# Cross-attention similarities moved into the layers' aside, a tensor clamp, and turned queries and keys issued ahead of the projections

### Which function is being tuned?

```python
# full attention (1024 x 1024 per sequence)
sim = cos(theta_q) @ cos(theta_k).T + sin(theta_q) @ sin(theta_k).T
out = softmax(sim / sqrt(128)) @ V
att = out @ Wo.T + bo
# a layer, local attention
q, k = rotary_xpos(l2norm(q) * qs, l2norm(k) * ksc)   # l2norm divides by max(norm, 1e-12)
o = softmax(mask(q_window @ k_two_windows.T)) @ v_two_windows
x = x + o @ wo;  x = x + mlp(layernorm(shift(x)))
```

### Which lines change?

Before, similarities and weighted values were a stretch of their own, in two halves of 512 queries with exponentials of all keys held in `big`. Now they are a generator and the first 33 steps of the aside, ahead of block0 (in the last batch they are the whole aside). They work in quarters of 256 queries; the exponentials of a quarter lie in the buffers of `r_c` and `z_c`, the results in `top` and `aa`, and PSUM banks 6 and 7 are used. The closing of a batch and two copies stand alone between batches. In slots 0, 8 and 9 the aside is pulled eight times, in the others five times. In a slot TensorE turns tile n-1 before it projects tile n, and ScalarE copies the turned queries and keys before it squares. The clamp of the sums of squares is a tensor-tensor maximum against a constant tile `least` (1e-24).

```diff
         v_c = sb("v_c", [P, T])
-        r_c = sb("r_c", [P, T])
-        z_c = sb("z_c", [P, T])
+        rz = sb("rz", [P, 2 * T])
+        r_c, z_c = rz[:, 0:T], rz[:, T:2 * T]
+        p_att = rz[:, :].rearrange("p (k n) -> p k n", k=NT)
...
 
-        out_tt, gate_c, o_tt = as_t(work[:, 0:T]), work[:, T:2 * T], as_t(work[:, 2 * T:3 * T])
-        att_c = work[:, 3 * T:4 * T]
+        out_tt, gate_c = as_t(work[:, 0:T]), work[:, T:2 * T]
+        o_tt, att_c = as_t(top), aa[:, 0:T]
         mean_c = sb("mean_c", [P, 1])
...
+        def pulls(n, place):
+
+            return (2, 2, 2, 2)[place] if n in (0, 8, 9) else (1, 1, 1, 2)[place]
+
         shifted, copied, copied2 = sig("shifted"), sig("copied"), sig("copied2")
...
 
-            def similarities(b, after):
+            def similarities(b):
 
                 pe.wait_ge(trig.sem, trig.at(b, 4))
-                for n in range(2 * NT):
-                    c, kt = n // NT, n % NT
-                    if n == 2:
-                        pe.wait_ge(y_done.sem, y_done.at(b * LAYERS, 0))
-                    if n == NT and after:
-                        finish(b)
-                    if n >= 4:
-                        pe.wait_ge(sim_exp.sem, sim_exp.at(b, n - 3))
-                    for f, (kf, qf) in enumerate([(e_b, e_a), (v_c, k_c)]):
-                        last = mm(ps[:, (n + 2) % 4, :], kf[:, kt * P:(kt + 1) * P], qf[:, c * HALF:(c + 1) * HALF],
-                                  start=(f == 0), stop=(f == 1))
-                    last.then_inc(sim_ps.sem, 1)
-
-            def middle_part(b, aside):
                 pe.wait_ge(va_sb.sem, va_sb.at(b, 1))
-                pe.wait_ge(out_done.sem, out_done.at(b, 0))
-                for m in range(NT):
-                    pe.wait_ge(sim_exp.sem, sim_exp.at(b, NT if m < NT // 2 else 2 * NT))
-                    if m >= 2:
-                        pe.wait_ge(pv_sb.sem, pv_sb.at(b, m - 1))
-                    for kt in range(NT):
-                        last = mm(ps[:, 4 + m % 2, 0:D + 1], p_att[:, kt, m * P:(m + 1) * P], v_att[:, kt, :],
-                                  start=(kt == 0), stop=(kt == NT - 1))
-                    last.then_inc(pv_ps.sem, 1)
-                    next(aside, None)
+                for q in range(4):
+                    for j in range(4):
+                        if j >= 2:
+                            pe.wait_ge(sim_exp.sem, sim_exp.at(b, 4 * q + j - 1))
+                        elif q:
+                            pe.wait_ge(pv_sb.sem, pv_sb.at(b, 2 * q + j - 1))
+                        for kt in (2 * j, 2 * j + 1):
+                            for f, (kf, qf) in enumerate([(e_b, e_a), (v_c, k_c)]):
+                                last = mm(ps[:, 6 + j % 2, kt % 2 * QUARTER:(kt % 2 + 1) * QUARTER], kf[:, kt * P:(kt + 1) * P],
+                                          qf[:, q * QUARTER:(q + 1) * QUARTER], start=(f == 0), stop=(f == 1))
+                        last.then_inc(sim_ps.sem, 1)
+                        yield
+                    yield
+                    for m in range(2):
+                        pe.wait_ge(sim_exp.sem, sim_exp.at(b, 4 * q + 4))
+                        for kt in range(NT):
+                            last = mm(ps[:, 6 + m, 0:D + 1], p_att[:, kt, m * P:(m + 1) * P], v_att[:, kt, :],
+                                      start=(kt == 0), stop=(kt == NT - 1))
+                        last.then_inc(pv_ps.sem, 1)
+                        yield
+                yield
                 pe.wait_ge(pv_sb.sem, pv_sb.at(b, NT))
-                turn8(0, lambda i: o_tt[:, i, :]).then_inc(at_ps.sem, 1)
+                turn8(6, lambda i: o_tt[:, i, :]).then_inc(at_ps.sem, 1)
+                yield
+                yield
                 pe.wait_ge(at_sb.sem, at_sb.at(b, 1))
-                two(4, w("ao"), att_c).then_inc(ao_ps.sem, 1)
+                two(6, w("ao"), att_c).then_inc(ao_ps.sem, 1)
+                yield
+                yield
+                pe.wait_ge(ao_sb.sem, ao_sb.at(b, 1))
...
                 for n in range(SLOTS):
-                    if n < NT:
-                        project(n)
-                    next(aside, None)
                     if 1 <= n <= NT:
                         turn_qk(n - 1)
                         if n >= 2:
                             pe.wait_ge(s_sub.sem, s_sub.at(li, n - 1))
                         mask_bank(n - 1, 3)
+                    if n < NT:
+                        project(n)
+                    for _ in range(pulls(n, 0)):
+                        next(aside, None)
                     if n < NT:
                         if n:
                             pe.wait_ge(qk_sb.sem, qk_sb.at(li, 2 * n - 1))
...
             def batch(b, aside):
-                middle_part(b, aside)
                 for l in range(LAYERS):
                     layer_part(b * LAYERS + l, b, l, aside)
                 for _ in aside:
                     pass
+                finish(b + 1)
...
             for _ in block0(0):
                 next(rotary, None)
             pe.wait_ge(tab_sb.sem, 4 * LAYERS)
-            similarities(0, after=False)
             with pe.Fori(0, B - 1) as b:
-                batch(b, block0(b + 1))
-                similarities(b + 1, after=True)
-            batch(B - 1, iter(()))
-            finish(B)
+                batch(b, itertools.chain(similarities(b), block0(b + 1)))
+            batch(B - 1, similarities(B - 1))
...
-            def similarities(b, after):
-                if after:
-                    finish(b)
-
-                for n in range(2 * NT):
-                    c, kt = n // NT, n % NT
-                    act.wait_ge(sim_ps.sem, sim_ps.at(b, n + 1))
-                    fn(p_att[:, kt, c * HALF:(c + 1) * HALF], ps[:, (n + 2) % 4, :], ACT.Exp, scale=D ** -0.5).then_inc(sim_exp.sem, 1)
+            def similarities(b):
+                for q in range(4):
+                    for j in range(4):
+                        yield
+                        act.wait_ge(sim_ps.sem, sim_ps.at(b, 4 * q + j + 1))
+                        fn(p_att[:, 2 * j:2 * j + 2, :], ps[:, 6 + j % 2, :].rearrange("p (k n) -> p k n", k=2), ACT.Exp,
+                           scale=D ** -0.5).then_inc(sim_exp.sem, 1)
+                    for _ in range(3):
+                        yield
+                yield
+                yield
+                act.wait_ge(at_ps.sem, at_ps.at(b, 1))
+                fn(halves(att_c), both(6), ACT.Identity, bias=v("bv")).then_inc(at_sb.sem, 1)
+                yield
+                yield
+                act.wait_ge(ao_ps.sem, ao_ps.at(b, 1))
+                fn(halves(s_att[:, :]), both(6), ACT.Identity, bias=v("bo")).then_inc(ao_sb.sem, 1)
+                yield
...
                 for n in range(SLOTS):
-                    if n < NT:
-                        square(n)
-                    next(aside, None)
                     if 1 <= n <= NT:
                         take_qk(n - 1)
                     if n < NT:
+                        square(n)
+                    for _ in range(pulls(n, 0)):
+                        next(aside, None)
+                    if n < NT:
                         take_v(n)
-                    next(aside, None)
+                    for _ in range(pulls(n, 1)):
+                        next(aside, None)
                     if n < NT:
                         norms(n)
...
 
-            def similarities(b, after):
-                if after:
-                    finish(b)
-                    dve.wait_ge(out_done.sem, out_done.at(b, 0))
+            def start(b):
 
                 dve.wait_ge(y_c.sem, y_c.at(b, 1))
                 nc.vector.tensor_copy(y[:, :], xn1[:, :]).then_inc(y_in.sem, 1)
                 dve.wait_ge(y_in.sem, y_in.at(b, 1))
+                nc.vector.tensor_copy(h_s[0:64, :], y[0:64, :]).then_inc(copied.sem, 1)
                 dve.wait_ge(x_new.sem, x_new.at(b, 1))
                 nc.vector.tensor_copy(x_mid[:, :, :], x_in[:, :, :]).then_inc(x_mid_done.sem, 1)
-
-            def middle_part(b, aside):
-
-                for m in range(NT):
-                    dve.wait_ge(pv_ps.sem, pv_ps.at(b, m + 1))
-                    nc.vector.reciprocal(rden_att[:, m:m + 1], ps[:, 4 + m % 2, D:D + 1]).then_inc(pv_r.sem, 1)
-                    dve.wait_ge(pv_r.sem, pv_r.at(b, m + 1))
-                    ts_(o_tt[:, m, :], ps[:, 4 + m % 2, 0:D], rden_att[:, m:m + 1], None, ALU.mult).then_inc(pv_sb.sem, 1)
-                    next(aside, None)
                 dve.wait_ge(out_sent.sem, out_sent.at(b, 0))
 
+            def similarities(b):
+
+                for q in range(4):
+                    for _ in range(6):
+                        yield
+                    for m in range(2):
+                        i = 2 * q + m
+                        dve.wait_ge(pv_ps.sem, pv_ps.at(b, i + 1))
```

(76 more changed lines are left out.)

### What did one profiled run look like?

The page is one execution under the profiler, slowest core; times in us unless marked ns, Lnnn a source line. Parts: engine busy times, 40 slices in busy tenths (PEclk is TensorE's granted clock), DMA queues, the critical chain, the costliest instruction groups (busy, mean ns, idle before and its releaser), DMA issues.

```text
span 3559.9 us, 41142 instructions
## 1 busy us (share of the span) xinstructions
PE 2491.3 (70%) x15664; PEld 1427.7 (40%) x15792; DVE 2020.2 (57%) x3057; ACT 1579.6 (44%) x2379; POOL 875.9 (25%) x420
## 2 busy tenths in 40 slices
PE   3576766867677667766678666786766867668776
PEld 2243344443444434443344433443334433344433
DVE  4238466474755747466563655737466384663564
ACT  3236544373444534445344553435544355443443
POOL 0004141141411314023140322304132041411331
PEclk7688888988889888888898888898888988879887
DMA  1000000100001000000000000000000100101010
GB/s 53 0 27 19 22 17 5 37 17 22 18 2 40 14 25 17 25 19 11 27 14 31 15 19 19 11 31 18 17 22 8 34 15 17 25 5 33 21 30 11
DMA packets 47150, 72.53 MB, mean 20 GB/s; under 512 B 6225, under 2 KB 22993, under 8 KB 46673
## 3 DMA queue, kind: packets, MB, share of 16 engines
q1 hardware_dynamic: 46928, 69.57, 7.4%
HBM read 33.90 MB, written 4.19 MB: 11 GB/s over the span
## 4 chain that ended last, share of the span: by engine, by line
PE 45%; DVE 25%; ACT 15%; issue 13%; POOL 2%; SPq 0%; DMA 0%; POOLq 0%; ACTq 0%; DVEq 0%
PE ps L506 6%; PE ps L346 6%; PE ps L649 5%; ACT big L705 5%; PE ps L622 4%; PE ps L518 3%; DVE big L1266 3%; ACT L705 3%; PE ps L352 3%; PE ps L545 3%; DVE ssq L1270 2%; PE ps L655 2%; PE ps L590 2%; PE ps L546 2%; PE ps L607 2%
## 5 line engine op out<-in xcount | busy, mean ns | idle before, releaser
L705 ACT ACTIVATE big<-ps 128x512 f32<-128x512 f32 x896 | 497.3, 595 | 606.2 <-PE ps L545 252.5
L1389 POOL TENSOR_TENSOR work<-work,big 128x1024 f32<-128x1024 f32 x128 | 300.9, 2351 | 1548.7 <-DVE big L1266 1548.7
L1385 POOL TENSOR_TENSOR work<-work,rden 128x1024 f32<-128x1024 f32 x128 | 248.9, 1945 | 744.9 <-DVE rden L1289 744.9
L1262 DVE TENSOR_TENSOR work<-ps,rotary_tables 128x1024 f32<-128x1024 f32 x128 | 155.7, 1216 | 316.9 <-ACT big L705 316.8
L1393 POOL TENSOR_TENSOR work<-work,rn 128x1024 f32<-128x1024 f32 x128 | 265.9, 2077 | 162.2 <-ACT rn L705 162.2
L607 PE MATMUL ps<-layer_w,h_s 128*128 128x512 f32 x256 | 158.4, 704 | 208.3 <-ACT big L705 208.3
L1287 DVE TENSOR_REDUCE den<-work 128x8 f32<-128x1024 f32 x128 | 155.6, 1216 | 210.1 <-ACT work L705 209.1
L590 PE MATMUL ps<-big,v_shift 128*64 128x64 f32 x2048 | 178.2, 250 | 136.3 <-ACT big L705 136.3
L590 PEld LDWEIGHTS ps<-big,v_shift 128*64 128x64 f32 x2048 | 161.8, 163 | 170.7 <-issue 170.7
L346 PE MATMUL ps<-z_c,front_w 128*128 128x512 f32 x256 | 155.1, 737 | 84.1 <-DVE z_c L1073 54.6
L649 PE MATMUL ps<-big,mlp_w 128*128 128x512 f32 (+1 forms) x384 | 193.6, 656 | 0.0
(11 more groups left out here) (213 smaller groups left out, 4950.1 us busy)
## 6 DMA issues: line engine op xcount, KB each, us to landing
v_shift<-v_win SPq DMA_DIRECT2D x240, 128.0 KB, 2.3
mlp_w<-in_mlps SPq DMA_DIRECT2D x16, 533.0 KB, 5.2
layer_w<-in_layers SPq DMA_DIRECT2D x32, 256.0 KB, 3.8
layer_w<-in_layers SPq DMA_DIRECT2D x16, 512.0 KB, 4.9
x_in<-in_x SPq DMA_DIRECT2D x8, 512.0 KB, 4.7
out<-work SPq DMA_DIRECT2D x8, 512.0 KB, 3.7
big<-in_table SPq DMA_DIRECT2D x1, 2048.0 KB, 9.9
front_w<-in_front SPq DMA_DIRECT2D x1, 1408.0 KB, 5.7
```

The lines of the kernel that those rows point to most:

```text
L705: return nc.scalar.activation(out, in_, func, **more)
L1385: add(p, p, each(rden[:, i % 2, :], P), ALU.mult).then_inc(p_norm.sem, 1)
L1389: add(rot[:, i % 2, :], rot[:, i % 2, :], rot_sin, ALU.add).then_inc(rot_sum.sem, 1)
```

### How long did it take before?

| | |
|---|---|
| time, median of 3 | 3549.72 us (3546.94 to 3556.27) |
| profiled execution: its time, its span | 3561.71 us, 3559.9 us |
| TensorE matmul busy | 2491.3 us, 70% |
| VectorE busy | 2020.2 us, 57% |
| ScalarE busy | 1579.6 us, 44% |
| GpSimd busy | 875.9 us, 25% |
| granted TensorE clock, mean | 0.856 |
| chain that ended last, by engine | PE 45%, DVE 25%, ACT 15%, issue 13%, POOL 2% |

### What happened to the run time?

Slower: a run takes 7.0% more time than it did.

The changed kernel takes 3800.19 us (3798.49 to 3807.25, 4 runs) against 3552.99 us of the kernel before beside it: ratio 1.0698, 95% interval 1.0671 to 1.0725. It is 247 us slower.

What follows compares the result with a forecast made beforehand. TensorE alone was taken to bound the 49 us serial stretch, chains across engines the layers. -41 +30 -14 = -25 us for seven batches, about -45 for the last: together -220 us, 3330 us, range 3220 to 3430.

Steps and rivals of the forecast that it cites:

- the forecast's sum: Whole steady batch: -41 +30 -14 = -25 us for each of seven batches.
- Turning queries and keys ahead of the projections ... I count zero.: Order within a slot: scores come forward, squares go back by about 1 us of transposes; counted as zero.
- The forecast's own sentence on how it could end on the other side: Layers extended by 43 us, 16 slots by 2.2 us each: +23 us per batch, about 3730 us; slower had chance 0.06.
- That gives back 41 us per batch.: Between batches: the 49 us serial stretch goes, some 8 us of closing and opening stay exposed.
- I charge 30 us: In the layers: some 43 us of moved TensorE work, in 33 aside steps, lengthens each batch by 30 us.
- the forecast's rival: In the layers: similarities extend them by their full 43 us, part of the way to about 3730 us; slower, 0.06.
- the 45 us expected from that batch: Last batch: no block0 and more room for the aside, so about -45 us.
- As a tensor operation it saves about 1.1 us.: Clamp between sum of squares and norms: 18 us saved per batch of 16 tiles, 14 counted as reaching the end.
- the 270 us given for the last batch's layers: Last batch's layers without aside, kernel before: said to take 270 us, with TensorE 69% busy.

### Why was the prediction wrong?

The forecast was 3330 us, 220 us faster; the change made the kernel 247 us slower (ratio 1.0698). The main cause is the new order in a slot, which the forecast counted as nothing: with the old order put back the kernel was 187 us faster. (A slot is one turn of the pipeline that takes the tiles of 128 tokens through a layer; the aside is the other work, the moved similarities and the next batch's first block (block0), whose steps are spread over the slots.) In the third batch the forecast's sum was -25 us; the measured one is +27: the order +20.5, the shorter serial stretch -35, the longer layers +42, the clamp nothing.

- **"Turning queries and keys ahead of the projections ... I count zero."** This step failed. With the old order put back on TensorE and ScalarE and all else of the change kept, the kernel took 3612.96 us, 187 us less; the order alone, put into the kernel before, cost 132 us; and with TensorE's order put back but ScalarE's kept the changed kernel took 3981.58 us, so that ScalarE's half is enough to cost time. The forecast looked at what the order delays (squares, by about 1 us of transposes) and at what it brings forward, and called it even. But a slot is a loop that passes from values through projections, squares, rotation, norms and weight copies to the next values. The transposes had run beside that loop and now stand in it: eight of them take 1.94 us there, with 0.43 us of mask and, in five of the seven turns, 0.75 us of issue, up to 3.1 us a slot. The rest of the 4.3 us (10.5 to 14.8 us a slot, where no aside runs) was not separated. Two things go along with it: the granted clock of that layer fell from 0.84 to 0.75, and the values took 1.97 us, where some slots of before show 1.18; and all seven turns of the chain now pass through the projections, where only three had. In a steady batch, with the aside in the slots, the order costs 20.5 us, in the last batch 37.5 us. The forecast's own sentence on how it could end on the other side had this step, at 35 us per batch; it gave a slower kernel a chance of 0.06.
- **"That gives back 41 us per batch."** The serial stretch between two batches (last `y` to first rotation) fell by 35 us with the old order (58.2 to 23.0 us). The step missed what the first projection would wait for. The weights of the first layer are asked for behind the output's store and the next input; before, the similarities ran over that load. In the changed kernel 103.9 us of waiting end with it. With the load asked for earlier the kernel with the old order took 3557.34 us instead of 3612.96, and the serial stretch 16.0 us, 42 us less than before: without that wait the forecast's 41 us hold.
- **"I charge 30 us"** for the similarities in the layers, against 43 us of TensorE work. With the old order the layers grew by 42 us in the third batch: this was the other half of the forecast's rival (the full 43 us), and its size came true, though not in the way that either of them said. The slots that hold the similarities are hardly longer than before (109.6 us, against 111.0 us in the third batch and 107.0 to 108.8 us in the other steady ones); TensorE's busy time in them rose from 70.8 to 96.2 us, 88%. The growth lies later, where block0's steps are now: slots 8 and 9 carry eight steps of the aside instead of four, and what follows the rotation of the last tile grew from 74.0 and 75.7 to 94.4 and 94.5 us, some 15 us of each up to the last tile's values. In the last batch, without block0, these stretches stayed (66.0 and 65.2 us against 65.4). There the slots of the first layer grew by 31 us instead (73.2 to 104.4), and the 45 us expected from that batch came to 0. Leaving out half of the similarities gave 44 us back over the whole kernel, 40% of the 110 us (8 times 13.8, an estimate) of TensorE time removed. How much of the rest is the denser packing of the aside and how much the waits of block0's steps wasn't separated.
- **"As a tensor operation it saves about 1.1 us."** It saved next to nothing: the clamp of the sums of squares took 1315 ns against 1335 ns. The forecast compared it with a tensor operation of 0.16 us that ran while GpSimd was idle, and took the kind of instruction for the cause. The trace of the kernel before already showed otherwise: the clamp started 1.08 us after GpSimd's addition of 2.35 us (medians) and ended within 0.05 us of its end in all 128 tiles, as it does in the changed kernel. With the addition made to wait for the clamp, in the kernel before, the clamp took 174 ns. The Trainium skill, page "SBUF — State Buffer", section "Who interferes with whom", says that a VectorE instruction with two SBUF inputs contends with a GpSimd instruction that reads SBUF, that `tensor_scalar` can as well, in its two-port modes, and that `tensor_reduce` never does; the traces agree for all three (1315 ns, 1335 ns, and 1.21 us for the reduction beside the same addition, as without it), though they don't show in which mode the old clamp ran. By that section the new clamp was to contend with the addition as well.
- Even the saving was not to be had where the forecast counted it: with every clamp at 174 ns the kernel before took 1.0011 (0.9995 to 1.0026) of its time, and GpSimd's addition, whose result the same tile needs, then started 1.4 us later while the clamp ended 1.1 us earlier. That run moves the addition too, so it doesn't show what a short clamp alone would be worth.
- One reading: the 270 us given for the last batch's layers are a window that begins some 20 us inside them; from the first rotation to the last `y` they took 282 us. No term of the sum rests on it.

With the old order put back 70 us remain (1.0191). The spans of the two profiled executions differ by 50 us only, as the one of the kernel before was above its median: the part ahead of the first layer wins 45 us, the first batch's layers lose 43, the next six batches lose 8.7 us each, the last is even. Asking for the load earlier takes 56 of the 70 us away. Similarities moved, with the old order and the load asked for earlier, came out 0.45% above the kernel before (0.29 to 0.62%), not faster. The order costs more with the moved similarities (187 us) than in the kernel before (132 us); why wasn't tested.

### What carries over to other kernels?

In a pipeline over tiles, follow the loop from one tile to the next through all engines before moving an instruction: here the transposes cost nothing beside the loop, and ahead of its next step they were paid in every turn, with their wait; putting back TensorE's order without ScalarE's made it worse still. Work that filled a serial stretch also hid a load, and an engine that looks 68% busy on average did not absorb it: the layers grew by 42 us for some 43 us of work. Ask what the stretch was hiding, and where the work that is displaced will go. Before replacing a slow small instruction, see what ran beside it and whether both end together.

### What did the runs show of the hardware?

A clamp of 128x16 on VectorE took 1.3 us beside GpSimd's addition over 128x1024, as tensor-scalar and as tensor-tensor operation alike, and 0.174 us with GpSimd idle, 128 times out of 128. Moved behind the clamp, GpSimd's addition had a mean of 2711 ns instead of 2351: 72 of the 128 still took 2.3 to 2.4 us, and the other 56, each beside operations of VectorE's that belong to the aside, 2.7 to 4.2 us. Eight transposes took 1.94 us when TensorE had waited 2.16 us before them (granted clock 0.50 while they ran) and 1.04 us right behind projections (granted clock 1.00), in the changed kernel with the orders put back, one slot apart: the same instructions at TensorE's lower and at its higher level, 1.2 and 2.4 GHz:

```profile
3466.04 1.94 PE L565 MATMUL ps<-const,work 128*128 128x128 f32 x8 [2.16 <-POOL work L1415]
...
3474.00 1.04 PE L565 MATMUL ps<-const,work 128*128 128x128 f32 x8
```
